# Two chained recurrences: the steps of a span written out, and one early-output matmul in each step

## What was changed

The loops over i on PE, ACT and DVE become Python loops, so that the 16 x 32 steps of a call stand in the program one after the other with constant semaphore values; GpSimd and SyncE keep their loops. The early output's matmuls are spread, one in each step of the last span, over two banks in turn (6 and 7), and the zero matmuls of that span are gone. The two uses of the `l_chain` semaphore become two semaphores (`l_leaked`, `l_summed`), `g_chain` is renamed, and the waits before the two scans change their order.

```diff
@@ -521,7 +521,7 @@
                 for q in range(KC):
                     project(pe, bank[g][0], w_in[g], inputs(g, 0), q)
 
-            with pe.Fori(0, NI) as i:
+            for i in range(NI):
                 for u in range(U):
                     st = i * U + u
                     p, s = u // G, u % G
@@ -559,21 +559,19 @@
                         last = pe.matmul(k.banks[0][0:B, :], grouped(k.hidden[:])[:, q, :], w2[:, q, :], start=(q == 0), stop=(q == KC - 1))
                         if q == KC - 1:
                             last.then_inc(xw_ps, 1)
-                    elif outputs and u % (2 * KC) < KC:
-
-                        o = u // (2 * KC)
-                        if u % KC == 0:
-                            pe.wait_ge(early_ready, i * KC + o + 1)
-                        for n in range(2 * (u % KC), 2 * (u % KC) + 2):
-                            b, q = n // KC, n % KC
-                            last = pe.matmul(k.banks[7][:, b * OT:(b + 1) * OT], k.layer[:, b, q, o * P:(o + 1) * P],
-                                             early_steps(i)[:, :, q, b], start=(n == 0), stop=(q == KC - 1), skip_group_check=True)
-                        if u % KC == KC - 1:
+                    elif outputs:
+                        g, n = st // (2 * KC), st % (2 * KC)
+                        if n == 0 and g >= 2:
+                            pe.wait_ge(early_ready, g)
+                        b, q = n // KC, n % KC
+                        last = pe.matmul(k.banks[6 + g % 2][:, b * OT:(b + 1) * OT], k.layer[:, b, q, g % KC * P:(g % KC + 1) * P],
+                                         early_steps(i)[:, :, q, b], start=(n == 0), stop=(q == KC - 1), skip_group_check=True)
+                        if n == 2 * KC - 1:
                             last.then_inc(early_ps, 1)
                     elif not (with_l and with_g):
 
                         for _ in range(3):
-                            pe.matmul(k.banks[2 if with_l else 6][0:B, :], warm[:, 0:B], warm[:, :], start=True, stop=True)
+                            pe.matmul(k.banks[2][0:B, :], warm[:, 0:B], warm[:, :], start=True, stop=True)
 
         @block.scalar
         def _(act):
@@ -587,7 +585,7 @@
                 begin(g, 0)
             if with_g:
                 begin(R, 1)
-            with act.Fori(0, NI) as i:
+            for i in range(NI):
                 for u in range(U):
                     st = i * U + u
                     p, s = u // G, u % G
@@ -606,7 +604,7 @@
                     if with_l:
                         act.wait_ge(l_pre, st + 1)
                         act.activation(first(add_l[:]), turned(tl, s), ACT.Sigmoid).then_inc(l_gate, 1)
-                        act.wait_ge(l_chain, 2 * st + 2)
+                        act.wait_ge(l_summed, st + 1)
                         if s == 0:
 
                             act.wait_ge(l_added, i * 2 + p + 1)
@@ -687,7 +685,16 @@
             dve.memset(warm[:], 0.0).then_inc(ready, 1)
             dve.wait_ge(ready, 1)
 
-            with dve.Fori(0, NI) as i:
+            def early_output(g):
+                i, o = g // KC, g % KC
+                if o == 0:
+                    dve.wait_ge(early_stored, 16 * i + 16)
+                dve.wait_ge(early_ps, g + 1)
+                dve.scalar_tensor_tensor(o_sb[:].rearrange("p (t c b) -> p b t c", c=KC, b=B)[:, :, :, o],
+                                         early_steps(i)[:, :, o, :].rearrange("p t b -> p b t"), 2.0,
+                                         k.banks[6 + g % 2][:, 0:B * OT].rearrange("p (b t) -> p b t", b=B), ALU.mult, ALU.add).then_inc(early_ready, 1)
+
+            for i in range(NI):
                 for u in range(U):
                     st = i * U + u
                     p, s = u // G, u % G
@@ -703,38 +710,33 @@
                         dve.transpose(tz[:], bank[Z][p][:, 0:P]).then_inc(pre_z, 1)
                     if with_l:
                         dve.wait_ge(l_h, st + 1)
-                        dve.tensor_tensor(second(add_l[:]), at(k.h_leaky, before), leak[:], ALU.mult).then_inc(l_chain, 1)
+                        dve.tensor_tensor(second(add_l[:]), at(k.h_leaky, before), leak[:], ALU.mult).then_inc(l_leaked, 1)
                     if with_g:
-                        if outputs and u % (2 * KC) == KC + 1:
-
-                            o = u // (2 * KC)
-                            if o == 0:
-                                dve.wait_ge(early_stored, 16 * i + 16)
-                            dve.wait_ge(early_ps, i * KC + o + 1)
-                            dve.scalar_tensor_tensor(o_sb[:].rearrange("p (t c b) -> p b t c", c=KC, b=B)[:, :, :, o],
-                                                     early_steps(i)[:, :, o, :].rearrange("p t b -> p b t"), 2.0,
-                                                     k.banks[7][:, 0:B * OT].rearrange("p (b t) -> p b t", b=B), ALU.mult, ALU.add).then_inc(early_ready, 1)
+                        if outputs and st and st % (2 * KC) == 0:
+                            early_output(st // (2 * KC) - 1)
                         dve.wait_ge(z_gate, st + 1)
-                        dve.scalar_tensor_tensor(second(add_g[:]), second(times_g[:]), 1.0, h, ALU.subtract, ALU.mult, reverse0=True).then_inc(g_chain, 1)
+                        dve.scalar_tensor_tensor(second(add_g[:]), second(times_g[:]), 1.0, h, ALU.subtract, ALU.mult, reverse0=True).then_inc(g_kept, 1)
                         dve.wait_ge(h_ps, st + 1)
                         dve.transpose(th[:], bank[H][p][:, 0:P]).then_inc(pre_h, 1)
-                        dve.wait_ge(cand, st + 1)
-                        dve.wait_ge(g_chain, st + 1)
                         if s == 0:
                             dve.wait_ge(g_added, i * 2 + p + 1)
+                        dve.wait_ge(g_kept, st + 1)
+                        dve.wait_ge(cand, st + 1)
                         dve.tensor_tensor_scan(pairs_at(k.h_gru, u + 1), times_g[:], add_g[:], 0.0, ALU.mult, ALU.add).then_inc(g_h, 1)
                     if with_l:
                         dve.wait_ge(l_ps, st + 1)
                         dve.transpose(tl[:], bank[L][p][:, 0:P]).then_inc(l_pre, 1)
                         if s == 0:
                             dve.wait_ge(x_ring_in, i * 2 + p + 2)
+                        dve.wait_ge(l_leaked, st + 1)
                         dve.wait_ge(l_gate, st + 1)
-                        dve.wait_ge(l_chain, 2 * st + 1)
-                        dve.tensor_tensor_scan(up[:], x_ring[:, p, 2 * S * s:2 * S * s + 2 * S], add_l[:], 0.0, ALU.mult, ALU.add).then_inc(l_chain, 1)
+                        dve.tensor_tensor_scan(up[:], x_ring[:, p, 2 * S * s:2 * S * s + 2 * S], add_l[:], 0.0, ALU.mult, ALU.add).then_inc(l_summed, 1)
                     if adapter and u == ADAPT_AT + KC:
                         dve.wait_ge(xw_out, 16 * i + 16)
                         dve.wait_ge(xw_ps, i + 1)
                         dve.tensor_tensor(xw[:], k.banks[0][0:B, :], b2[:], ALU.add).then_inc(xw_ready, 1)
+            if outputs:
+                early_output(NI * KC - 1)
     clear_semaphores(nc, sems + with_l * [k.leaky_in] + with_g * [k.gru_in])
 
 
```

More of the change, by code:

```diff
@@ L430, in recurrences @@
             add_l, up = (sb(n, [P, 2 * S]) for n in ("l_gate_and_h", "l_update"))
-            xp_l_in, x_ring_in, l_ps, l_pre, l_gate, l_chain, l_h, l_added = (sem("l_" + n) for n in (
-                "xp_in", "x_ring_in", "ps", "pre", "gate", "chain", "h", "added"))
+            xp_l_in, x_ring_in, l_ps, l_pre, l_gate, l_leaked, l_summed, l_h, l_added = (sem("l_" + n) for n in (
+                "xp_in", "x_ring_in", "ps", "pre", "gate", "leaked", "summed", "h", "added"))
         if with_g:
@@ L438, in recurrences @@
             rh = sb("rh", [P, KC, G * B])
-            xp_g_in, r_ps, z_ps, h_ps, pre_r, pre_z, pre_h, r_gate, z_gate, cand, rh_ready, g_chain, g_h, g_added = (sem("g_" + n) for n in (
-                "xp_in", "r_ps", "z_ps", "h_ps", "pre_r", "pre_z", "pre_h", "r_gate", "z_gate", "cand", "rh_ready", "chain", "h", "added"))
+            xp_g_in, r_ps, z_ps, h_ps, pre_r, pre_z, pre_h, r_gate, z_gate, cand, rh_ready, g_kept, g_h, g_added = (sem("g_" + n) for n in (
+                "xp_in", "r_ps", "z_ps", "h_ps", "pre_r", "pre_z", "pre_h", "r_gate", "z_gate", "cand", "rh_ready", "kept", "h", "added"))
         warm = sb("warm", [P, D], BF16)
```

## What the kernel has to compute

```python
def step(h, z_t):                                   # layer 0, leaky
    gate = jax.nn.sigmoid(h @ Wh.T + z_t @ Wz.T + b)
    h_new = jnp.tanh(h * leak + gate * z_t)
    return (h_new, h_new)
...
def step(h, xs):                                    # layer 2, GRU
    xzt, xrt, xht = xs
    z = jax.nn.sigmoid(xzt + h @ U_z + vz)
    r = jax.nn.sigmoid(xrt + h @ U_r + vr)
    hh = jnp.tanh(xht + r * h @ U + vh)
    h_new = (1.0 - z) * h + z * hh
    return (h_new, h_new)
...
x = x + leaky(x); x = x + mixture(x); x = x + gru(x); x = x + x @ layer[b]   # layer: 512 x 512 for each b
```

## Where the time went without the edit

| what | value |
|---|---|
| median time | 11572.88 us |
| the profiled execution's own time | 11606.82 us |
| its span | 11605.0 us |
| PE busy / weight loads / DVE / ACT | 91% / 72% / 41% / 21% |
| PE idle before matrix products of the recurrences (L119), put down to issue | 339.5 us, 198 times, longest 3.7 us |
| the same, put down to ACT h_leaky L613 | 265.8 us, 486 times |
| granted clock 2300 to 4000 us / 9300 to 11300 us | 0.97 / 0.98 |

### Profiler output for the unedited kernel

One profiled execution on the slowest core, in us unless ns is written; L12 is line 12 of the kernel. 1 busy time (PEld: TensorE's weight loads), 2 busy tenths in 40 slices (PEclk: granted clock), 3 DMA queues, 4 the chain that ended last, 5 costly groups with the idle time before them and its releaser, 6 DMA issues. The chain is left out here.

```text
span 11605.0 us, 623960 instructions
## 1 busy us (share of the span) xinstructions
PE 10536.0 (91%) x285961; PEld 8358.6 (72%) x285967; DVE 4723.3 (41%) x19229; ACT 2404.3 (21%) x10971; POOL 313.6 (3%) x739
## 2 busy tenths in 40 slices
PE   6777789999999889999999889999999889999999
PEld 3444438888888648888888558888888457777776
DVE  2222224444444324444444334444444233333333
ACT  1111102222222102222222112222222111111111
POOL 0000000000000000000000000000000000000000
PEclk9999999999999999999999999999999989999999
DMA  2000160000000250000000330000000520000000
GB/s 83 24 31 25 72 250 5 5 5 5 5 5 5 102 208 5 5 5 5 5 5 5 157 154 5 5 5 5 5 5 5 205 110 6 6 6 6 8 6 13
DMA packets 67625, 455.74 MB, mean 39 GB/s; under 512 B 8833, under 2 KB 8833, under 8 KB 39778
## 3 DMA queue, kind: packets, MB, share of 16 engines
q1 hardware_dynamic: 50658, 381.17, 8.4%
q10 hardware_dynamic: 9216, 16.78, 0.4%
q0 software_dynamic: 5120, 16.78, 0.4%
HBM read 364.30 MB, written 50.40 MB: 36 GB/s over the span
## 5 line engine op out<-in xcount | busy, mean ns | idle before, releaser
L119 PE MATMUL bank<-weights,h_gru 128*2 128x128 f32 x131072 | 4145.3, 277 | 307.4 <-issue 261.3
L119 PEld LDWEIGHTS bank<-weights,h_gru 128*2 128x2 f32 x131072 | 3502.0, 112 | 720.4 <-issue 337.3
L119 PE MATMUL bank<-weights,h_leaky 128*2 128x128 f32 (+1 forms) x65536 | 2278.0, 277 | 341.2 <-ACT h_leaky L613 265.8
L119 PEld LDWEIGHTS bank<-weights,h_leaky 128*2 128x2 f32 (+1 forms) x65536 | 1799.7, 98 | 698.1 <-ACT h_leaky L613 555.5
L119 PE MATMUL bank<-weights,rh_run 128*2 128x128 f32 (+1 forms) x65536 | 2263.6, 278 | 29.9 <-issue 4.9
L119 PEld LDWEIGHTS bank<-weights,rh_run 128*2 128x2 f32 (+1 forms) x65536 | 1657.0, 98 | 579.6 <-DVE rh_run L701 524.3
L699 DVE STREAM_TRANSPOSE r_t_run<-bank 128x128 f32<-128x128 f32 x2048 | 649.2, 317 | 1250.8 <-PE bank L119 1241.5
L728 DVE STREAM_TRANSPOSE l_t_run<-bank 128x128 f32<-128x128 f32 x2048 | 649.0, 317 | 773.6 <-PE bank L119 659.7
L720 DVE STREAM_TRANSPOSE h_t_run<-bank 128x128 f32<-128x128 f32 x2048 | 649.1, 317 | 667.7 <-PE bank L119 655.2
L608 ACT ACTIVATE l_gate_and_h_run<-l_t_run 128x8 f32<-128x8 f32 x2048 | 444.4, 217 | 1943.3 <-DVE l_t_run L728 1943.3
L703 DVE STREAM_TRANSPOSE z_t_run<-bank 128x128 f32<-128x128 f32 x2048 | 649.1, 317 | 396.9 <-PE bank L119 192.2
(11 more groups left out here) (159 smaller groups left out, 4283.3 us busy)
## 6 DMA issues: line engine op xcount, KB each, us to landing
weights<-in_w_key SPq DMA_DIRECT2D x64, 2048.0 KB, 8.2
weights<-in_w_value SPq DMA_DIRECT2D x64, 2048.0 KB, 13.0
ada_w_run<-in_w SPq DMA_DIRECT2D x16, 1024.0 KB
xin_run<-expert_in SPq DMA_DIRECT2D x64, 256.0 KB, 12.9
expert_out<-yo_run ACTq DMA_DIRECT2D x64, 256.0 KB, 10.1
weights<-in_wg SPq DMA_DIRECT2D x12, 1024.0 KB, 14.8
weights<-in_ug SPq DMA_DIRECT2D x12, 1024.0 KB, 21.9
acts<-in_x SPq DMA_DIRECT2D x8, 1024.0 KB, 19.8
```

The costliest lines, as they stand in the source:

```text
L119: last = pe.matmul(bank[32 * j:32 * j + m, 0:P], states[:, q, :], w[:, q, j * P:(j + 1) * P], start=False, stop=(q == KC - 1), tile_positi ...
```

## On the chip

Change in run time: -3.8%.

The changed kernel takes 11137.73 us (median of 4 runs, 11135.59 to 11139.48) against 11572.49 us for the kernel before on the same chip: a ratio of 0.9622, with a 95% interval of 0.9605 to 0.9638, or 435 us less. The profiled execution took 11139.48 us with a span of 11137.6 us.

What follows compares the result with a forecast made beforehand. A chain of steps was taken to bound the kernel, each state product waiting for the state, broken at loop jumps. Gains of 468 + 30 + about 35 us made 533 us, hence 11040 us, between 10960 and 11160.

Steps and rivals of the forecast that it cites:

- The jumps: Where loops jump back, 15 times a call, the chain breaks; written out, 333, 90 and 45 us go, 468 in all.
- stutters of issue: Short stutters of issue inside the iterations may go too: up to some 40 us, about 35 in the sum.
- The split semaphore and the order of waits: Splitting the semaphore and reordering the waits was claimed to be worth about nothing.
- The early output in each step: In 256 steps of the last span one early matmul takes half the pair's 0.94 us on PE: 30 us gained.
- The clock without the zero matmuls: Zero matmuls that go were filling gaps; PE remains busy most of each step, so its clock was expected to hold.
- Straight code that runs short of instructions in every step: Code outruns instruction fetching, 0.25 us in each of 2560 steps: 640 us lost, about 11680 us; chance of slower 0.04.

## Review

### Why the prediction was right, and where its terms were off

The measured 11138 us lies inside the range of 10960 to 11160, and the direction was right. But the gain is 435 us and not the 533 of the forecast, and the time lies 22 us from the upper end: one term put at about nothing took back some 150 us. The main cause is the one named: the loops jumped back 15 times in each of five calls, and each jump broke the chain of steps. Written out alone, the loops made the kernel 560 us faster (11566.6 to 11006.4). In the interleaved spans a jump showed as 2.98 us of idle PE, a second wait of 2.10 us, and matmuls at about half speed after it. The second wait in the timeline of PE before, and the window behind it (its last columns are PE's granted clock, the DMA share and GB/s):

```profile
...
3104.76 1.89 PE L119 MATMUL bank<-weights,h_gru 128*2 128x128 f32 x32 [2.10 <-issue]
...
```

```profile
...
3104.00:3109.00 5.00, 4.25 (x84) 2.98 (x87) 0.86 (x4) 0.43 (x2) 0.00 (x0) 0.50 0.01 3
...
```

The granted clock was 0.50 there, the lower of the two levels (1.2 of 2.4 GHz), behind those two idle stretches, and 1.00 in the ordinary steps ahead and behind. In the changed kernel the clock is 1.00 over all five spans.

- **The jumps, predicted at 468 us, and stutters of issue at about 35.** About right. Writing out PE's loop alone gave 372 us, with DVE's and ACT's code as it was; 130 us more were DVE's own waits at the 45 jumps of the interleaved spans. Together 502 us, against 503. That the sum held does not mean that its picture was complete: the argument spoke of PE alone, while DVE had a stall of its own at the same place, hidden behind PE's: in the trace of before, too, DVE's next instruction comes 2.8 to 3.1 us behind its jump at each of those 45. Had only PE's loop been written out, the same forecast would have been 130 us off.
- **The split semaphore and the order of waits, predicted at about nothing.** This is the term that failed. The change moved the wait that ends last to stand directly before the scan, where it gets an instruction of its own; the scan starts 0.10 us behind the end of what it waits for, against 0.03 in the other order. With the two waits before each scan exchanged, and nothing else, the changed kernel went from 11137.7 to 10983.3 us: the order takes back 154 us. The delay is 0.07 us a step (idle time of the GRU scan 0.354 against 0.286 us), and it counts in full where one recurrence runs alone: the leaky span loses 36.6 us and the last span 33.9. In the interleaved spans the median step is 4.02 us instead of 3.96, 29 to 32 us a span.
- **What the prediction left out.** Before, the wait of the leaky scan for its gate was a register instruction of its own, the scan started 0.13 us behind the gate, and its idle time was 0.382 us. With constant values the scan itself waits for the gate and starts 0.03 us behind it. Writing the loops out brings the idle time to 0.286 us, 51 us in the leaky span by the trace (1190.2 against 1138.9). The whole change keeps part of this, since its order of the waits leaves 0.356.
- **The early output in each step, predicted at 30 us.** The last span takes 2046.2 us with the loops written out and the pairs as before, and 2019.6 us with one matmul in each step and the waits exchanged: 27 us. The whole times differ by 23 us. What the spreading and the missing zero matmuls did each by itself was not tested.
- **The clock without the zero matmuls, expected to hold.** It did: 1.00 in the last span.
- **Straight code that runs short of instructions in every step (the case for a slower kernel).** It did not happen: with the loops written out, the median interleaved step is 3.96 us, against 3.97 before, and the mean of the steps other than the first of an iteration fell from 4.03 to 3.97 us.

In sum: 560 us from the loops, of which 51 are the leaky scan's waits, and about 25 us from the early output, less some 150 us from the order of the waits, make the measured 435 us.

### What to carry to other kernels

Where a loop's body is long and its chain tight, the first step of an iteration should be measured against the others, on every engine in the chain: here a jump cost 3 to 7 us, and taking it from one engine uncovered the next engine's. When an instruction waits for two semaphores, look in the trace which of the waits became an instruction of its own, and let it be the early one. With constant values that was here the wait written last; with the loop's register values it was, for the leaky scan, the one written first. Read the idle time before that instruction again after every edit: 0.07 us before each scan took back some 150 of the 560 us that the loops had given.

### What the runs showed of the hardware

**The order of two waits on one DVE instruction is not free.** The same two semaphores, written in the other order ahead of the same scan, moved its start by 0.07 us on average over 2048 steps (726.0 against 584.6 us for the GRU scan, 728.5 against 585.3 for the leaky one). The trace shows the way: the wait written last runs as an instruction of its own (EVENT_SEMAPHORE) ahead of the scan. If it is the late one, the scan starts 0.10 us behind the end of what it waits for, in the median; if it is the early one, it has run long before, and the scan starts 0.03 us behind. With the loop's register values the leaky scan had its late wait in a register instruction, and started 0.13 us behind.

**Which engines stalled at a jump.** PE waited at the jumps of all five calls. DVE's next instruction came 2.8 to 3.1 us behind its jump at all 45 jumps of the interleaved spans, with PE's loop written out or not, and 0.3 to 0.4 us behind it in the leaky and the last span; ACT's came within 0.3 us everywhere. An iteration has, by the records of the trace, 391 instructions on DVE in the interleaved spans, 169 in the leaky span and 273 in the last, 134 to 236 on ACT, and 2398 to 8744 on PE: the longest bodies stalled and the shorter ones did not. The Trainium skill, "Advanced Engine Details and Errata", section "ISA Cache", says that an engine keeps its instructions in only two lines of 256 each, and more on TensorE. By that, bodies of up to 236 instructions touch at most two lines, and those of 273 and 391 may touch a third, by where they begin; this fits what was measured if the body of 273 lies within two. The three interleaved calls are one program text, so DVE's 45 stalls are one body at one place, and no run here varied the length by itself: it is not shown that the length is the cause.

The Trainium skill, "Advanced Engine Details and Errata", section "Control Flow Timing", gives about 108 ns for a compare-and-branch. The trace has 0.08 us on PE and 0.06 on DVE for such a branch at the end of a loop, where it does not jump; where PE's jumps, its record takes 3.3 to 4.8 us. So on PE it is the jump back that costs and not the branching. The queue named instruction fits this for PE; before, and with PE's loop alone written out:

```profile
...
q8 instruction: 2375, 38.91, 1.4%
...
```

```profile
...
q8 instruction: 2219, 36.36, 1.4%
...
```

With all three loops written out it is again 2219 packets, so DVE's and ACT's loops have no part in the saving. The 156 packets, of 16.4 KB each, are about two for each of PE's 75 jumps. The kernel with PE's loop alone written out executes only 3072 instructions fewer (623960 to 620888), which at 38.91 MB / 623960 = 62 bytes each is 0.2 of the 2.55 MB saved. That the rest were instructions fetched past the loop's end and thrown away is an inference from the counts.

**What is left at the seam.** The first step of an iteration still takes 4.30 us against 3.98 in the interleaved spans of the changed kernel, PE waiting 0.30 us for DVE; 45 times 0.3 us is about 14 us. The trace shows DVE's multiply in that place (`rh_run`, L708) taking 0.47 us where it usually takes 0.17: in 36 of the 45 first steps, each time beside one of GpSimd's adds of the states. That the add is the cause was not tested.
